# Latent attention: packed maximum bursts, paired projections in the sums' bank, all pair sums on GpSimd

**Profiler page.** One profiled execution on the slowest core, in us unless ns is written; L12 is line 12 of the kernel. 1 busy time (PEld: TensorE's weight loads), 2 busy tenths in 40 slices (PEclk: granted clock), 3 DMA queues, 4 the chain that ended last, 5 costly groups with the idle time before them and its releaser, 6 DMA issues.

```text
span 782.1 us, 11243 instructions
## 1 busy us (share of the span) xinstructions
PE 657.5 (84%) x4178; PEld 261.1 (33%) x4178; DVE 483.0 (62%) x564; ACT 457.1 (58%) x803; POOL 336.3 (43%) x350
## 2 busy tenths in 40 slices
PE   4996578988888898888876969995999889888996
PEld 4552112222222222222223425542344343333442
DVE  0546557777677767773117467876478468458674
ACT  1445245747474747575725445666675775776674
POOL 4016046666656565757760056700232323224333
PEclk9878579999999999999998889997899999999999
DMA  8011303400000000000011000000000000000000
GB/s 186 1 41 41 81 2 73 91 2 2 2 1 1 1 2 1 1 1 3 1 49 59 1 0 1 0 2 0 1 0 2 0 1 1 0 1 1 13 14 27
DMA packets 11969, 13.83 MB, mean 18 GB/s; under 512 B 3488, under 2 KB 8080, under 8 KB 11536
## 3 DMA queue, kind: packets, MB, share of 16 engines
q1 hardware_dynamic: 11920, 13.18, 7.1%
HBM read 5.77 MB, written 1.05 MB: 9 GB/s over the span
## 4 chain that ended last, share of the span: by engine, by line
PE 54%; DVE 23%; ACT 10%; issue 9%; POOL 2%; DMA 1%; SPq 0%; POOLq 0%; ACTq 0%; DVEq 0%
DVE part_max L1293 7%; PE stT L875 7%; PE bank L899 6%; PE bank L638 5%; PE bankY L654 4%; PE bankM L667 4%; ACT probs L1002 4%; DVE hid L1576 3%; PE stT L610 3%; PE stT L768 2%; DVE hT L1316 2%; PE stT L614 2%; PE stT L624 2%; DVE hidh L1581 2%; POOL hidh L503 2%
## 5 line engine op out<-in xcount | busy, mean ns | idle before, releaser
L1293 DVE TENSOR_REDUCE part_max<-stT 128x4 f32<-128x2048 f32 (+1 forms) x96 | 168.7, 1758 | 84.6 <-PE stT L614 56.5
L503 POOL TENSOR_TENSOR hidh<-hid,hidh 128x1024 f16<-128x1024 f32 x32 | 76.1, 2378 | 187.2 <-ACT hidh L1172 187.2
L1002 ACT ACTIVATE probs<-bank 128x512 f32<-128x512 f32 (+2 forms) x256 | 112.0, 492 | 75.0 <-PE bank L638 67.8
L1576 DVE TENSOR_TENSOR hid<-bankY,hid 128x1024 f32<-128x1024 f32 x64 | 78.3, 1223 | 67.3 <-PE bankY L886 59.7
L638 PE MATMUL bank<-q_st,lat 97*128 97x512 f16 (+3 forms) x384 | 107.5, 342 | 11.3 <-ACT probs L1002 4.5
L899 PE MATMUL bank<-hidh,w2h 128*128 128x512 f16 x384 | 93.9, 380 | 19.2 <-DVE hidh L1581 10.4
L875 PE MATMUL stT<-xnh,w1h 128*128 128x512 f16 x384 | 98.0, 394 | 0.0
L1167 ACT ACTIVATE hid<-stT 128x1024 f32<-128x1024 f32 x64 | 65.0, 1016 | 20.6 <-PE stT L875 20.6
L1172 ACT ACTIVATE hidh<-hid 128x1024 f16<-128x1024 f32 x64 | 67.1, 1049 | 16.9 <-DVE hid L1576 16.6
L453 POOL TENSOR_TENSOR probs<-probs 128x768 f32<-128x768 f32 (+1 forms) x24 | 50.0, 2085 | 48.9 <-PE bankY L654 42.8
L638 PEld LDWEIGHTS bank<-q_st,lat 97*128 97x128 f16 x384 | 31.2, 98 | 103.2 <-ACT probs L1002 55.6
(11 more groups left out here) (268 smaller groups left out, 992.0 us busy)
## 6 DMA issues: line engine op xcount, KB each, us to landing
q_st<-xc SPq DMA_DIRECT2D x8, 256.0 KB, 5.1
w<-in_w SPq DMA_DIRECT2D x2, 1024.0 KB, 5.9
x_rows<-in_x SPq DMA_DIRECT2D x4, 256.0 KB, 5.0
q_st<-q_hi SPq DMA_DIRECT2D x16, 64.0 KB, 2.0
q_st<-q_hi SPq DMA_DIRECT2D x8, 128.0 KB, 2.5
q_st<-sq SPq DMA_DIRECT2D x4, 256.0 KB, 5.2
out<-x_rows SPq DMA_DIRECT2D x4, 256.0 KB, 2.3
wmod<-in_wmod SPq DMA_DIRECT2D x2, 384.0 KB, 4.7
```

Source lines behind the costliest of these rows:

```text
L503: pool.tensor_tensor(hidh[:, u % HH, 1, :], hid[:, u % HB, :], hidh[:, u % HH, 0, :], ALU.subtract)\
L1002: A(probs_of(t)[:, j, 0:width], bank[e % 2][:, 0:width], ACT.Exp).then_inc(S["exp_done"], 1)
L1293: V.tensor_reduce(part_max[:, half, :, i:i + 1], heads_max[:, :, 0:width], AX.X, ALU.max)\
L1576: V.tensor_tensor(h2, bankY[:].unsqueeze(1).broadcast_to([P, 2, CH]), h2, ALU.mult)\
```

**Starting point.**

- device time, median of 3 (lowest to highest): 777.16 us (776.93 to 781.86)
- the profiled execution: its own time, its span: 783.8 us, 782.1 us
- PE busy: 657.5 us (84%)
- DVE busy: 483.0 us (62%)
- ACT busy: 457.1 us (58%)
- POOL busy: 336.3 us (43%)
- largest entries of the chain that ended last: issue 9%; DVE part_max L1293 7%; PE stT L875 7%
- four mask products of one burst (chain of waits): 0.33 us
- PE, DVE, ACT, POOL busy in the stretch 170 to 230 us: 53.8, 42.3, 38.7, 40.1 of 60 us

**Computes.**

```python
def _L0_attn_ref(x_bld, Wq, Wkv_down, Wk_up, Wv_up, Wout):
    q_blhd = jnp.einsum('bld,dhk->blhk', x_bld, Wq)
    latent_bll = jnp.einsum('bld,dc->blc', x_bld, Wkv_down)
    k_blhd = jnp.einsum('blc,chk->blhk', latent_bll, Wk_up)
    v_blhd = jnp.einsum('blc,chk->blhk', latent_bll, Wv_up)
    attn = jnp.einsum('bqhd,bkhd->bhqk', q_blhd, k_blhd) / jnp.sqrt(...)
    ...
    attn = softmax(where(causal mask, attn, neg_inf))
    y_blhd = jnp.einsum('bhqk,bkhd->bqhd', attn, v_blhd)
    return jnp.einsum('bqhd,hdo->bqo', y_blhd, Wout)
...
x = x + ga * _L0_attn_ref(h, ...)
```

**Change tried.** Twelve bursts a group become nine: each fills all 512 columns of the four banks, narrow blocks being packed two to a burst. The bursts stand at fixed places of a group (step, first or second half). The pair sums are all made on GpSimd and used at odd steps, five behind the pair's first step. The projections of two groups are accumulated in one bank, a half (512 queries) at a time at step 8 of each group, in `bankM` and no longer in `stT`; the last two stand after the loop. VectorE normalises the first half of each group, GpSimd the second, into three slots of `y_n`. The turned maxima are negated after a step's exponentials. Elsewhere, waits are adapted to the new order and four weights lie in other partitions.

```diff
...
-HALVED = (2, 3)
-POOL_SUMS = [sum(1 if p in HALVED else 2 for p in range(n + 1)) for n in range(PAIRS)]
-LAG, SUM_LAG = 2, 4
-
-BURSTS = [(3, 0), (0, 0), (4, 0), (1, 0), (2, 0), (4, 1), (5, 0), (6, 0), (7, 0), (6, 1), (7, 1), (5, 1)]
+LAG, SUM_LAG = 2, 5
+VALUES_FIRST = (1, 5)
+
+BURSTS = [[(4, 0)], [(5, 0)], [(6, 0)], [(0, 0), (2, 0)], [(3, 0)], [(7, 0)], [(1, 0), (5, 1)], [(7, 1)],
+          [(4, 1), (6, 1)]]
 NB = len(BURSTS)
...
+PRE, EXTRA = NB + 1, ((1, 1), (3, 1))
+SLOTS = ((8, 1), (9, 1), (11, 0), (0, 1), (2, 1), (4, 0), (5, 0), (6, 1), (7, 1))
 STEPS = SUB * NG
-PROJECT = 9
-
...
+def columns(m):
+
+    at = 0
+    for i, half in BURSTS[m % NB]:
+        width = min(CH, (i + 1) * P - half * CH)
+        yield i, half, at, width
+        at += width
+
+
+def burst_table():
+
+    table, m = {}, PRE
+    for t in range(STEPS):
+        for part in range(2):
+            if ((t % SUB, part) in SLOTS or (t, part) in EXTRA) and m < NB * NG:
+                table[t, part] = m
+                m += 1
+    assert m == NB * NG
+    return table
+
+
+BURST_AT = burst_table()
 def turn_of(t):
-    return next((m // NB for m in bursts_of(t - 1) if m % NB == NB - 1), None) if t else None
+    return t // SUB + 1 if t % SUB == TURN and t // SUB + 1 < NG else None
 def project_of(t):
-    return t // SUB - 1 if t % SUB == PROJECT and t >= SUB else None
+    n = t // SUB - 2
+    return n if t % SUB == TURN and 0 <= n < TAIL else None
+
+
+def projected(g, c):
...
-        part_max = sa("part_max", [P, 2, GR, QB])
+        part_max = sa("part_max", [P, GR, 2 * QB])
         row_max = sa("row_max", [P, GR * QB])
...
-        q_stage = [y_n[:, r, :] for r in range(2)]
+        y_n = sa("y_n", [P, 3, 2, CH])
+        q_stage = [y_n[:, 0, r, :] for r in range(2)]
...
         def summed(eng, pp):
-            g, p = pp // PAIRS, pp % PAIRS
-            eng.wait_ge(S["sums_pool"], POOL_SUMS[-1] * g + POOL_SUMS[p])
-            if p in HALVED:
-                eng.wait_ge(S["sums_dve"], len(HALVED) * g + HALVED.index(p) + 1)
+            eng.wait_ge(S["sums_ready"], 2 * pp + 2)
...
+        def y_slot_free(eng, g, c):
+
+            if g >= 3:
+                eng.wait_ge(S["proj_done"], projected(g - 3, c) + 1)
...
+            def normalise(g):
+                pool.wait_ge(S["inv_ready"], 2 * g + 2)
+                pool.wait_ge(S["y_moved"], 2 * g + 2)
+                y_slot_free(pool, g, 1)
+                pool.tensor_tensor(y_n[:, g % 3, 1, :], y_raw[:, 1, :], ln_sum[:, 1, :], ALU.mult)\
+                    .then_inc(S["y_n1_ready"], 1)
...
+                if 2 * p + 1 in DIAG:
+                    pool.wait_ge(S["masked"], 16 * g + 2 * DIAG.index(2 * p + 1) + 2)
+                else:
                     pool.wait_ge(S["exp_done"], 8 * pp + 8)
-                else:
-                    pool.wait_ge(S["masked"], 16 * g + 2 * DIAG.index(2 * p + 1) + 2)
                 a, b = sum_pieces(pp, hs)
-                pool.tensor_tensor(a, a, b, ALU.add).then_inc(S["sums_pool"], 1)
+                pool.tensor_tensor(a, a, b, ALU.add).then_inc(S["sums_ready"], 1)
...
-            for t in range(STEPS + SUM_LAG):
-                g, k = t // SUB, t % SUB
+            for t in range(STEPS + 2):
+                if t % SUB == 6 and t > SUB:
+                    normalise(t // SUB - 1)
                 if 1 <= t <= STEPS and (t - 1) % SUB in DIAG:
                     mask(t - 1)
                 pp = (t - 2) // 2
                 if 0 <= pp < STEPS // 2:
-                    if t % 2 == 0:
-                        add_pair(pp, slice(2, 4))
-                    elif pp % PAIRS not in HALVED:
-                        add_pair(pp, slice(0, 2))
-                if k == 5 and g > 0 and g < NG:
-                    normalise(g - 1, 1)
-                if k == 9 and g < NG:
-                    normalise(g, 0)
-            normalise(NG - 1, 1)
-
-
-            pool.wait_ge(S["x_updated"], 2 * NG)
...
                     pe.wait_ge(S["consts"], 7)
                 else:
                     pe.wait_ge(S["max_taken"], m)
-                k0 = half * CH
-                width = min(CH, (i + 1) * P - k0)
-                for j in range(GR):
-                    r = slice(C0 * j, C0 * j + C0)
-                    last = mm(quad[j][:, 0:width], q_hi[bq][r, g % GR, i * P:(i + 1) * P],
-                              lat_hi[r, bq * L + k0:bq * L + k0 + width], start=True, stop=not diag)
-                if diag:
+                parts = list(columns(m))
+                diag = [at + width for i, half, at, width in parts if i // 4 == half]
+                for i, half, at, width in parts:
+                    k0 = bq * L + half * CH
                     for j in range(GR):
-                        last = mm(quad[j][:, width - P:width], identb[:], maskb[:], start=False, stop=True)
+                        r = slice(C0 * j, C0 * j + C0)
+                        last = mm(quad[j][:, at:at + width], q_hi[bq][r, g % GR, i * P:(i + 1) * P],
+                                  lat_hi[r, k0:k0 + width], start=(at == 0), stop=(at + width == CH and not diag))
+                for end in diag:
+                    for j in range(GR):
+                        last = mm(quad[j][:, end - P:end], identb[:], maskb[:], start=False, stop=(end == diag[-1]))
                 last.then_inc(S["scores_ready"], 1)
...
-            def project(g):
-                for c in range(2):
-                    pe.wait_ge(S["y_n_ready"], 2 * g + c + 1)
-                    mm(quad[c], vo[:, g % GR, :], y_n[:, c, :], start=True, stop=True).then_inc(S["proj_done"], 1)
+            def project(n):
+                first, c = n // 2 * 2, n % 2
+                to = bankM[:] if n < TAIL else quad[c]
+                if n < TAIL:
+                    pe.wait_ge(S["ln_done"], 2 * (n + 2) + 1)
+                pe.wait_ge(S[("y_n0_ready", "y_n1_ready")[c]], first + 2)
+                for g in (first, first + 1):
+                    m = mm(to, vo[:, g % GR, :], y_n[:, g % 3, c, :], start=(g == first), stop=(g > first))
+                m.then_inc(S["proj_done"], 1)
...
                 v = 2 * g + c
                 summed(pe, pp)
                 if kb == 0 and v > 0:
                     pe.wait_ge(S["ln_done"], v)
+                if kb == 0 and c == 1 and 0 <= g - 2 < TAIL:
+                    pe.wait_ge(S["x_updated"], g - 1)
                 for j in range(GR):
...
             pe.wait_ge(S["vo_ready"], 1)
             for t in range(STEPS + SUM_LAG):
-                turned, projected = turn_of(t), project_of(t)
-                todo = bursts_of(t)
+                turned, drawn = turn_of(t), project_of(t)
+                pp = (t - SUM_LAG) // 2 if t % 2 and t >= SUM_LAG else None
+                first = t % SUB in VALUES_FIRST
+                if first and 0 <= t - LAG < STEPS:
+                    values(t - LAG)
                 if t < STEPS:
                     scores_t(t, 0)
-                if 0 <= t - LAG < STEPS:
+                if first and pp is not None:
+                    sums(pp)
+                if not first and 0 <= t - LAG < STEPS:
                     values(t - LAG)
+                if (t, 0) in BURST_AT:
+                    burst(BURST_AT[t, 0])
+                if t < STEPS:
+                    scores_t(t, 1)
+                if not first and pp is not None:
+                    sums(pp)
+                if drawn is not None:
+                    project(drawn)
                 if turned is not None:
                     turn_max(turned)
-                if projected is not None:
-                    if turned is None:
-                        pe.wait_ge(S["max_taken"], min(NB * NG, todo[0] if todo else NB * NG))
-                    project(projected)
-                if t < STEPS:
-                    scores_t(t, 1)
-                if t % 2 == 0 and t >= SUM_LAG:
-                    sums((t - SUM_LAG) // 2)
-                if turned is not None:
                     pe.wait_ge(S["neg_max_ready"], turned + 1)
-                if projected is not None:
-                    pe.wait_ge(S["x_updated"], 2 * projected + 2)
-                for m in todo:
-                    burst(m)
+                if (t, 1) in BURST_AT:
+                    burst(BURST_AT[t, 1])
+            project(NG - 2)
             project(NG - 1)
-            pe.wait_ge(S["x_updated"], 2 * NG)
+            pe.wait_ge(S["x_updated"], NG)
             norm(1, lambda e, c: None, True)
...
-                logged = {7: (g, 0), 3: (g - 1, 1)}.get(k)
+                logged = {8: (g, 0), 4: (g - 1, 1)}.get(k)
                 if t < STEPS:
...
-                if turn_of(t) is not None:
-                    negate_max(turn_of(t))
...
                     exps(t, 1)
                 if logged and logged[0] >= 0:
                     inverse(*logged)
+                if turn_of(t) is not None:
+                    negate_max(turn_of(t))
...
             def take(m):
```

(128 more changed lines are left out.)

**Outcome.** Run time went down by 3.7%.

The changed kernel took 749.72 us (median of 4 runs, 747.71 to 755.39) against 779.42 us for the kernel before on the same chip: a ratio of 0.963, 95% interval 0.956 to 0.970. The profiled executions have spans of 753.7 and 782.1 us; each lies at the slow end of its kernel's runs.

The account below looks back on a forecast made before the run. The prediction took the loop through stT, between TensorE and VectorE, as the bound. Seven groups gaining 4.7 us each made 33 us, the terms outside cancelling: 777 - 33 = 744 us, 8 times in 10 between 729 and 764 us.

Parts of the forecast that it names:

- a loop through stT bounds the group, and that the change takes it off the path: TensorE fills stT's four banks, VectorE reduces them before the next burst; the change was to take this off the path.
- Nine reductions of 2.29 us: On VectorE, nine full reductions a group (20.6 us, two of them split in two) replace twelve (21.1 us).
- The pair sums as a cost of 5 us a group on VectorE: Two pair sums of about 2.5 us each per group, 5 us, leave VectorE.
- The group of 28.2 us without bursts: The last group, without bursts beside it, takes 28.2 us on TensorE and ScalarE in turn; base of the new group time.
- The bursts' work: Nine bursts of TensorE work a group, 0.40 us of scores and mostly 0.33 us of mask products each: 6.6 us.
- the overlap of 1 us: Gaps in which TensorE waits for an exponential were estimated to take in 1 us of the bursts' work a group.
- the 33.8 us forecast: Length of a group with bursts in the changed kernel: 34.8 us less 1 us, against 38.5 us before.
- 33 were forecast: Gain in the loop: seven groups with bursts, 4.7 us each, 33 us.
- The terms outside the loop: Bursts ahead of the loop fall from 13 to 10, about 1 us more gain; the paired projection afterwards gives 1 us back.
- The last two projections: Behind the loop, the paired projection after the last step gives back 1 us of the gain.
- The other side, 802 us with GpSimd late with sums and masks: GpSimd's waits of about 13 us stay, a group takes 42 us, the kernel 802 us; slower had a chance of 0.07.
- 29 were forecast: GpSimd, taking over 2 x 2.62 us of sums and losing one normalisation, busy some 29 of 34 us a group.

**Why the prediction was right, and where its sum was not.**

**The cause.** The kernel became 3.7% faster mainly because TensorE waits less inside a group: 2.6 us idle in place of 5.0, with the same 33.3 to 33.5 us of work. Of the 5.0 us, 4.2 were waits at `stT`, the four banks that one burst of scores holds until VectorE has reduced them (2.0 us for reductions, 1.6 for the row maximum, 0.6 behind the projections); 0.4 us of such waits are left. Neither of the two parts that were tried alone gives this. Moving the pair sums to GpSimd alone gave 0.5% (773.8 us); packing the bursts alone made the kernel 1.5% slower (791.3 us), about half of it in the group looked at by more idle time and half by a lower granted clock of TensorE. In the changed kernel, putting back half of the sums of two pairs cost 4 us (753.9), the projections in `stT` 9 us (759.2), both 15 us (765.1), bursts only at the ends of steps 7 us (756.5), and twelve bursts 51 us (800.4). By the group, which the scatter of the runs hardly touches, the first four cost 0.43, 0.67, 1.45 and 0.46 us. Nine full bursts are the part whose undoing costs by far the most, and alone they do not pay: on the old schedule VectorE and `stT` are the chain for 20 us of a group.

Not settled is which piece of the new schedule turns packing from a loss into a gain: with half sums, projections and even steps all put back the changed kernel still took 765.9 us, 25 less than packing alone; of that only 7 us (the order inside a step) are shown by a run, and a part is TensorE's clock, 0.99 in place of 0.94. The traces point to the pair sum on VectorE: in the kernel with packing alone it starts behind a reduction and 0.7 us after GpSimd's half, takes 2.73 us, and TensorE idles 2.08 us for the reduction behind it; in the changed kernel with these three parts put back it starts 0.04 us ahead of GpSimd's half and takes 1.23 us. The figure for twelve bursts is not the price of three hand-overs alone: three more places were taken in a group, and the mean granted clock of TensorE fell from 0.99 to 0.94.

**That a loop through stT bounds the group, and that the change takes it off the path: mostly right.** VectorE's busy time in a group fell from 28.2 to 23.6 us, as forecast from fewer and fuller reductions and the pair sums gone. But the loop is not off the path altogether: in the changed kernel the chain still runs through a reduction (1.76 us of it) and the row maximum (1.52 us) once a group. There it is nearly level with TensorE's own projection, which ends within 0.1 us of the row maximum: with the row maximum cut to 0.22 us the group became only 0.25 us shorter.

**Nine reductions of 2.29 us: right.** The mean in the changed kernel is 2293 ns.

**The pair sums as a cost of 5 us a group on VectorE: about right as busy time (2.94 + 2.74 us), wrong as a price on the path.** The forecast time did not use it directly, but the argument leaned on it. Alone, the move brought 0.75 us a group. More than half of what those instructions took was waiting for GpSimd's half: 2.94 us with 1.23 us of work. Put back into the changed kernel, where one starts just ahead of GpSimd's half and the other as GpSimd's ends, they take 1.23 and 1.47 us and cost 0.43 us a group. The Trainium skill, page "SBUF — State Buffer", section "Who interferes with whom", says that a VectorE instruction with two inputs in SBUF contends with a GpSimd instruction that reads SBUF, for ports that are an exclusive lock, and that `tensor_reduce` never contends on trn2. The traces agree, with 2.94 against 1.22 us for the sum, and with the row maximum at 1.51 us as an operation of two inputs and 0.22 us as a reduction.

**The group of 28.2 us without bursts: the step that failed.** The forecast laid its bursts upon this figure. The two rows taken for one group, 366.79 and 395.01 us, are ten steps apart and not twelve: the first is the row sum of step 0, the second that of step 10. The like row is at 362.18 us, so a group without bursts took 32.8 us. **The bursts' work was taken too large, 6.6 us; the overlap of 1 us held.** Nine bursts added 4.0 us to the 31.9 us that such a group takes in the changed kernel: TensorE's busy time grew by 33.3 - 28.5 = 4.8 us and its idle time fell by 0.8. Only five of the nine bursts hold mask products, and in a row with other products the scores of a burst take 0.33 us, not 0.40. From the 33.8 us forecast, 4.6 more for the steps without bursts, 0.9 less that they saved, and 5.6 - 4.0 = 1.6 less for the bursts give the 35.9 us measured. The loop gave 20.8 us where 33 were forecast, and even of these some 2 us belong to the first group, where TensorE's granted clock was higher (0.91 for 0.76 between 110 and 130 us).

**The terms outside the loop were too small.** Ahead of it 1 us was forecast and 5.8 seen. Profiles of kernels with the same opening differ there by up to 7 us, but all with ten bursts reach the first transfer of `bankY` earlier (94.2 to 101.2 us) than all with thirteen (102.4 to 107.0 us). The last two projections cost 1.0 us more than the last two of before (7.2 against 6.2 us from the last transfer of `bankY` to the last update), as forecast; the rest of the kernel behind the loop was 1.8 us shorter all the same, and the cause of that is open. That the total (749.7 us for 744) came out near is in part luck: the two spans differ outside the loop by 7.6 us where the forecast had nothing in sum, and the kernel before, forecast from at 777 us, has a median of 779.4 us beside the changed one.

**The other side, 802 us with GpSimd late with sums and masks, did not come.** It was busy 26.5 us of a group in place of 24.2, where 29 were forecast, and its idle time fell from 14.3 to 9.4 us: its waits were slack. TensorE's matmuls waited for its masks 3.3 us in the whole stretch of 100 to 370 us.

**What to carry to other kernels.**

When a burst of work holds a shared buffer until another engine has emptied it, count per group not only the hand-overs but what else stands in that engine's queue between two of them: fewer, fuller bursts made the kernel slower on the old schedule, and taking them away cost more than the whole gain on the new one. Before two rows are taken as one period, identify the step of both by a neighbour that occurs once a period. Test a combined change by undoing its parts as well as by doing them alone, since here the parts alone made the time 0.5% shorter and 1.5% longer, and the whole 3.7% shorter.

**What the runs showed of the hardware.**

A VectorE operation of two SBUF operands on 32 columns took 0.19 us by itself and 1.51 or 2.17 us beside a GpSimd sum; as a reduction of one operand over the same data it took 0.22 us beside the same sum. A pair sum of 1024 columns on VectorE took 1.23 us by itself. Where GpSimd's sum had started first, VectorE's took 2.74 to 3.01 us and GpSimd's 2.36; where VectorE's started 0.05 us ahead, it took 1.23 us and GpSimd's 3.40. The later one waits, and the wait shows as busy time inside its duration, not as idle time. In the changed kernel with twelve bursts a group, where waits for `stT` held TensorE to 1.40 us of work in 3.00 us, the granted clock of the next 4 us was 0.61 of full speed, and a row sum took 1.93 us in it, where equal ones took 1.07 us at full clock. The Trainium skill, page "TensorE: Matmul & The Clock Gate", Part 1, has two levels of 1.2 and 2.4 GHz; the ratio of 1.8 between the two row sums agrees with most of the longer one having run at the lower level.
